# Gate and up matmuls between the two pairs of scores in TensorE's step

## What was changed

TensorE's step was: both pairs of scores, weighing, gate and up, lent bank. It becomes: first pair of scores, gate and up (in steps that have them), second pair, weighing, lent bank. The functions gate_up, weigh and lent_bank, all waits and the programs of the other engines are as before.

```diff
-                def scores(st):
+                def scores(st, hp):
 
                     par, qh, kb = st // (2 * JT), st // JT % 2, st % JT
-                    if st % (2 * JT) == 0:
+                    if st % (2 * JT) == 0 and hp == 0:
                         pe.wait_ge(stack_loaded[par], affine(it, 16 * NSTACK, 16 * NSTACK))
-                    for hp in range(2):
-                        if st or sg.carry:
-                            pe.wait_ge(s["exp_done"], affine(it, 2 * STEPS, 2 * st + hp - 1))
-                        for h in (2 * hp, 2 * hp + 1):
-                            last = M(ps[:, h, :], kst[par][:, h, kb * P:(kb + 1) * P],
-                                     qst[par][:, h, qh * QH:(qh + 1) * QH], start=True, stop=True)
-                        last.then_inc(s["scores_ready"], 1)
+                    if st or sg.carry:
+                        pe.wait_ge(s["exp_done"], affine(it, 2 * STEPS, 2 * st + hp - 1))
+                    for h in (2 * hp, 2 * hp + 1):
+                        last = M(ps[:, h, :], kst[par][:, h, kb * P:(kb + 1) * P],
+                                 qst[par][:, h, qh * QH:(qh + 1) * QH], start=True, stop=True)
+                    last.then_inc(s["scores_ready"], 1)
...
                 for st in range(STEPS):
-                    scores(st)
+                    scores(st, 0)
+                    if st in sg.gu:
+                        gate_up(sg.gu[st])
+                    scores(st, 1)
                     if st:
                         weigh(it, st - 1)
                     elif sg.carry:
                         weigh(it - 1, STEPS - 1)
-                    if st in sg.gu:
-                        gate_up(sg.gu[st])
                     for use in sg.at[st]:
                         lent_bank(use)
```

## The computation

```python
sc = (-einsum('bhqi,bhki->bhqk', q[..., :1], k[..., :1])
      + einsum('bhqc,bhkc->bhqk', q[..., 1:], k[..., 1:])) / dh ** 0.5
at = softmax(sc, axis=-1)
out = einsum('bhqk,bhkc->bhqc', at, vv)
...
gate = silu(einsum('th,eih->eti', xf, w_gate))      # I = 352, E = 8, top 2
up = einsum('th,eih->eti', xf, w_up)
down = einsum('eti,ehi->eth', gate * up, w_down)
out = einsum('eth,te->th', down, combine)
```

## Baseline

| | before |
|---|---|
| time, median of 3 runs (lowest, highest) | 906.43 us (906.17, 908.23) |
| span of the profiled execution, first to last instruction | 903.9 us |
| PE busy (TensorE matmuls) | 765.8 us, 85% |
| ACT busy (ScalarE) | 584.6 us, 65% |
| DVE busy (VectorE) | 494.1 us, 55% |
| POOL busy (GpSimd) | 150.5 us, 17% |
| mean granted TensorE clock | 0.932 of full speed |

### Profiler output for the unedited kernel

One profiled execution on the slowest core, in us unless ns is written; L12 is line 12 of the kernel. 1 busy time (PEld: TensorE's weight loads), 2 busy tenths in 40 slices (PEclk: granted clock), 3 DMA queues, 4 the chain that ended last, 5 costly groups with the idle time before them and its releaser, 6 DMA issues.

```text
span 903.9 us, 14421 instructions
## 1 busy us (share of the span) xinstructions
PE 765.8 (85%) x4932; PEld 328.4 (36%) x4932; DVE 494.1 (55%) x1315; ACT 584.6 (65%) x684; POOL 150.5 (17%) x152
## 2 busy tenths in 40 slices
PE   1623998999749999799998999899998989999961
PEld 0310331222124445354453455444444444431211
DVE  7683266176215664456654565455663776527537
ACT  1312778877626786468765687566975767789850
POOL 7000006776000000000000000000000000057770
PEclk9955999999969999899998999989999989999985
DMA  3024302223412223221232223322234220132320
GB/s 105 26 74 184 158 29 75 93 90 105 155 63 78 80 97 115 100 97 55 96 120 104 81 86 99 119 80 73 86 107 131 96 70 11 51 94 77 97 76 23
DMA packets 39366, 80.31 MB, mean 89 GB/s; under 512 B 5152, under 2 KB 27680, under 8 KB 37024
## 3 DMA queue, kind: packets, MB, share of 16 engines
q1 hardware_dynamic: 35232, 71.42, 22.9%
q0 software_dynamic: 4096, 8.40, 3.1%
HBM read 54.63 MB, written 25.17 MB: 88 GB/s over the span
## 4 chain that ended last, share of the span: by engine, by line
PE 57%; DMA 15%; DVE 11%; POOL 7%; ACT 4%; issue 4%; SPq 3%; POOLq 0%; DVEq 0%
PE ps L1211 17%; PE ps L1228 16%; DMA vst<-v_aug 10%; PE ps L1276 10%; PE ps L1243 5%; PE ps L1148 4%; POOL v_all L453 3%; POOL xn_all L453 3%; ACT ex L522 3%; PE ps L1172 3%; DMA qk_parts<-partT 3%; SPq L331 2%; DVE xn_all L612 1%; PE ps L1178 1%; DMA qk_parts<-ex 1%
## 5 line engine op out<-in xcount | busy, mean ns | idle before, releaser
L522 ACT ACTIVATE ex<-ps 128x1024 f32<-128x1024 f32 x512 | 496.5, 1022 | 207.4 <-PE ps L1228 205.9
L1228 PE MATMUL ps<-qst,kst 128*128 128x512 bf16 x1024 | 279.4, 390 | 63.8 <-DMA vst<-v_aug 60.5
L1211 PE MATMUL ps<-ex,vst 128*9 128x512 f32 x2048 | 272.8, 605 | 4.3 <-DVE osb L1012 4.0
L1228 PEld LDWEIGHTS ps<-qst,kst 128*128 128x128 bf16 x1024 | 87.3, 100 | 208.9 <-ACT ex L522 88.7
L453 POOL DMA_INDIRECT xn_all<-expert_out,slot x32 | 31.7, 989 | 586.1 <-DMA expert_out<-ys_s 576.7
L1276 PE MATMUL ps<-xs_hi,w_hi 128*128 128x256 f32 (+1 forms) x234 | 77.0, 329 | 5.8 <-DVE xs_hi L1055 3.8
L1276 PEld LDWEIGHTS ps<-xs_hi,w_hi 128*128 128x128 f32 (+1 forms) x234 | 42.0, 180 | 106.9 <-issue 82.8
L1012 DVE COPY osb<-ps 128x512 f32<-128x512 f32 x32 | 22.1, 691 | 97.3 <-PE ps L1211 97.3
L1211 PEld LDWEIGHTS ps<-ex,vst 128*9 128x9 f32 x2048 | 30.4, 88 | 116.6 <-issue 107.0
L444 POOL DMA_INDIRECT expert_in<-xn_all,slot x64 | 64.1, 1001 | 42.1 <-DVE slot L832 22.9
L518 ACT ACTIVATE th<-ps 128x256 f32<-128x256 f32 (+1 forms) x117 | 44.9, 383 | 40.1 <-PE ps L1276 40.1
(11 more groups left out here) (185 smaller groups left out, 635.0 us busy)
## 6 DMA issues: line engine op xcount, KB each, us to landing
w_ex<-wpack SPq DMA_DIRECT2D x39, 544.0 KB, 3.3
kst<-qk_parts SPq DMA_DIRECT2D x16, 576.0 KB
qst<-qk_parts SPq DMA_DIRECT2D x48, 192.0 KB
qk_parts<-partT SPq DMA_DIRECT2D x42, 128.0 KB
xs_s<-expert_in SPq DMA_DIRECT2D x39, 128.0 KB, 3.4
expert_out<-ys_s SPq DMA_DIRECT2D x39, 128.0 KB, 1.7
expert_in<-w_ex SPq DMA_DIRECT2D x9, 512.0 KB, 7.5
v_aug<-vbuf SPq DMA_DIRECT2D x8, 288.0 KB, 2.5
```

Source lines behind the costliest of these rows:

```text
L522: A(ex[:, st % 2, 2 * hp:2 * hp + 2, :], ps[:, 2 * hp:2 * hp + 2, :], ACT.Exp, scale=DH ** -0.5, bias=SHIFT).then_inc(s["exp_done"], 1)
L1211: last = M(bank(O_BANK)[32 * h:32 * h + VA, :], vst[par][:, kb, h * VA:(h + 1) * VA], ex[:, st % 2, h, :], start=(kb == 0), stop=(kb == JT ...
L1228: last = M(ps[:, h, :], kst[par][:, h, kb * P:(kb + 1) * P], qst[par][:, h, qh * QH:(qh + 1) * QH], start=True, stop=True)
```

## Forecast, written ahead of the run

Took TensorE to bound the kernel between about 300 and 770 us. Waits of four full iterations and a short one make about 75 us, less some 1.5 us an iteration leaves about 66: 972 us; predicted 970, range 945 to 990.

## Measured

Change in run time: +8.5%.

| | before | after |
|---|---|---|
| time, median of 5 runs (lowest, highest) | 906.59 us (906.17, 908.23) | 985.18 us (977.42, 987.48) |
| ratio to before, 95% interval | | 1.0847 (1.0810 to 1.0884) |
| span of the profiled execution (its time) | 903.9 us | 975.4 us (977.42) |
| mean granted TensorE clock of it | 0.932 | 0.955 |

The kernel became 8.5% slower. The profiled execution is the shortest of the five; the other four took 983.99 to 987.48 us, at a mean clock of 0.944 to 0.948 instead of 0.955. What follows is read from the profiled one.

A forecast was written before the change was run, and what follows sets the result against it.

The forecast's parts named there:

- TensorE bounds the woven stage: Between about 300 and 770 us TensorE's slices stand at 90% busy or more; the stack's wait, some 60 us, the only long one.
- the exponentials' even spacing buys nothing: On ScalarE the evenly spaced exponentials bring no gain, since TensorE waits for none of them.
- h becomes late by 1.0 to 1.4 us in 11 of the 24 steps with gate and up: Gate matmul waits for VectorE's h, made behind the lent bank's reading; 13 to 14 us in a full iteration.
- The sum: Gate and up about 0.5 us behind the first score; waits about 75 us, leaving about 66 us, 972 us in all.
- In six steps more the fresh xs_lo is late by about 0.3 us: In six more of a full iteration's gate and up jobs, xs_lo comes about 0.3 us late, 2 us together.
- Some 1.5 us an iteration disappears in the wait for the stack: Of the added time, some 1.5 us an iteration vanishes in TensorE's wait for the stack, leaving about 66 us.
- The strongest way to the other side: VectorE reaches h before the lent reading ends, no wait forms, score waits shrink: 903 us; chance of faster 0.03.

## Review

### Why the time went up, and where the prediction stood

**Main cause: TensorE waits for VectorE's product h.** Each gate and up job needs h of the job two earlier. VectorE makes that h behind the reading of the lent bank, the PSUM bank which TensorE fills last in its step. Before, in the step read closely, gate and up started 1.93 us behind the first score and 0.26 us after h was done. Moved between the pairs they could start 0.24 us behind it, some 1.7 us earlier, while h stayed where it was, so TensorE waits: 63.6 us in 52 waits by the trace, against 1.2 us in one before; by the lengths of steps, 77.7 us in the 11 steps of each full iteration (10 in the short one) that this can hit. Six more steps of an iteration, right behind a new tile, wait for VectorE's fresh split of the tile (23.7 us), and the load at the start of an iteration gives back about as much (24.3). With VectorE's gate and h alone moved ahead of that reading, the kernel took 946.4 instead of 985.2 us, and these steps cost 14.9 us instead of 77.7; the same move in the kernel before changed nothing (0.9992). TensorE's order itself costs little: the 13 steps of a full iteration in which gate and up don't move, or move without a new wait, kept their length within 0.1 us in sum. With h early and the first third of each tile's gate and up put back behind the weighing, the rest still stood between the score pairs and the time was 915.7, 0.7% over before. For the first third no run separates its place from the wait for the fresh tile.

Point by point:

- *TensorE bounds the woven stage, and the exponentials' even spacing buys nothing.* It held: those 13 steps got no shorter, and TensorE's waits for exponentials were 1.2 us in all before and 1.8 after. The slices of the kernel before were not all 90% busy, though: some stood at 7 or 8 tenths, around the starts of iterations, where TensorE waited for the load.
- *h becomes late by 1.0 to 1.4 us in 11 of the 24 steps with gate and up.* The mechanism and the count held (52 waits recorded, 54 counted; a twelfth job of a full iteration also takes an h made one step earlier, but no reading of the lent bank stands ahead of that one). The size was low. A full iteration lost 15.9 to 17.5 us there, 1.4 to 1.6 a step, where 13 to 14 had been reckoned. The sum let the gate matmul start about 0.5 us behind the first score, and where nothing held it it started 0.24 behind; it left out the 0.13 us from h's end to the matmul's start; and in the second step of the last query block VectorE had first to wait for the weighing. That step lost 2.1 us in two full iterations and 3.7 in the two others, where the clock fell behind the wait (below).
- *In six steps more the fresh xs_lo is late by about 0.3 us, 2 us an iteration.* This term was mis-sized most: 4.8 to 4.9 us in a full iteration, 0.4 to 1.5 a step. By the list TensorE waits mainly for xs_hi, the first half of VectorE's split (18.0 us in 27 waits), which the sum took to be in time. In two of the six, at 1.2 to 1.5 us each, VectorE also comes to the new tile late, since its program has other work first. At the seventh tile of the fourth iteration it finishes the step before and splits the next weights: TensorE after the change had turned the rows at 473.90, and VectorE (timeline: start us, us, instruction) came to them at 474.92:

```profile
472.34 0.41 DVE L1098 SCALAR_TENSOR_TENSOR ga<-th,ps 128x256 f32<-128x256 f32 x1
472.79 0.42 DVE L1101 SCALAR_TENSOR_TENSOR hT<-ga,ps 128x256 f32<-128x256 f32 x1
473.12 1.22 DVE L723 TENSOR_TENSOR parts<-rest,parts 128x1024 bf16<-128x1024 f32 x1
474.26 0.28 DVE L1037 CAST w_hi<-w_ex 128x256 fp32r<-128x256 f32 x1
474.58 0.43 DVE L1039 TENSOR_TENSOR w_lo<-w_ex,w_hi 128x256 fp32r<-128x256 f32 x1
474.92 0.42 DVE L1055 CAST xs_hi<-ps 128x256 fp32r<-128x256 f32 x1
```

With VectorE's gate and h moved ahead, putting the first third of each tile's gate and up back behind the weighing took the time from 946.4 to 915.7.

- *Some 1.5 us an iteration disappears in the wait for the stack.* Mis-sized the other way: 5.4 to 6.6 us came back in a full iteration. Between 300 and 800 us the wait fell from 16.0 us (4 times) to 1.1 (twice); the rest goes with the clock, which fell behind the long wait (below). That longer steps give the load more time is argued, not tested by itself; it fits that less came back where the steps had grown less (1.3 us with gate and h alone moved ahead on VectorE).
- *972 us by the sum, 970 predicted with 945 to 990.* The profiled run took 977.4 and the median was 985.2, inside the range. In a full iteration the two kinds of waits cost 20.7 to 22.4 us where 15 to 16 had been reckoned, and 5.4 to 6.6 us came back where 1.5 had been, so the errors nearly cancelled: that the time came out so close is in part luck. The 8 us from the profiled run to the median lie in runs that left no trace, so what they are stays open.

The strongest way to the other side, that VectorE would reach h before the lent bank is read and no wait would form, did not come about: after the change VectorE stood idle 1.13 us until TensorE's transposes had filled the bank, read it, and made h behind that, and TensorE then waited 1.21 us for this h.

### What to carry to other kernels

Work of an engine that runs its program in order can gain from moving forward only as far as its producers are early. Before moving a consumer, find the producer's end in the timeline: here the slack was 0.26 us and the move some 1.7 us. Look also at what else the producing engine must do first by its own program order; moving that is often the change that has to come first. And a stretch that gets slower can shorten a wait for a load elsewhere, so the loss in the stretch and in the whole differ.

### What was not expected of the hardware

The wait for the stack, the loaded operands of an iteration, cost more than its own length. A window at the start of the fifth iteration, before: stretch, length, busy time of PE, PEld, DVE, ACT and POOL, granted clock, DMA share, GB/s; below it the scores of the first two steps.

```profile
478.00:484.00 6.00, 5.63 (x22) 1.48 (x26) 1.79 (x5) 2.35 (x3) 0.00 (x0) 0.54 0.25 96
...
478.37 1.88 PE L1228 MATMUL ps<-qst,kst 128*128 128x512 bf16 x4 [4.05 <-DMA vst<-v_aug]
...
482.49 1.54 PE L1228 MATMUL ps<-qst,kst 128*128 128x512 bf16 x4
```

After, the same place in the program:

```profile
508.00:512.00 4.00, 3.15 (x20) 0.94 (x18) 1.32 (x3) 2.08 (x3) 0.00 (x0) 1.00 0.46 147
...
509.01 1.04 PE L1227 MATMUL ps<-qst,kst 128*128 128x512 bf16 x4 [0.66 <-DMA vst<-v_aug]
...
511.22 0.60 PE L1227 MATMUL ps<-qst,kst 128*128 128x512 bf16 x2
```

Before, TensorE stood still for 4.05 us until 478.37, and the granted clock was at its lower level, 1.2 of 2.4 GHz, for most of 478 to 484 (0.54 on average): four score matmuls took 1.88 us there and 1.03 later. After, the wait was 0.66 us and the clock stayed at 1.00. By the lengths of steps this boundary gave back 5.8 us: 3.4 are the shorter wait, and 1.9 the first step, which took 4.12 us from its first score to the next step's before and 2.21 after.

A shorter wait is no guarantee, however. In each of the four full iterations after the change the gate matmul waits 1.85 us for h in the second step of the last query block. The wait and the weighing behind it in the third iteration and in the fourth, then windows behind the two waits:

```profile
360.05 0.35 PE L1275 MATMUL ps<-xs_hi,w_hi 128*96 128x256 f32 x1 [1.85 <-DVE hT L1101]
...
361.63 1.90 PE L1211 MATMUL ps<-ex,vst 128*9 128x512 f32 x8
...
484.95 0.35 PE L1275 MATMUL ps<-xs_hi,w_hi 128*96 128x256 f32 x1 [1.85 <-DVE hT L1101]
...
486.27 1.05 PE L1211 MATMUL ps<-ex,vst 128*9 128x512 f32 x8
...
361.00:364.00 3.00, 3.00 (x13) 0.67 (x12) 0.00 (x0) 1.29 (x2) 0.00 (x0) 0.50 0.26 82
486.00:489.00 3.00, 3.00 (x22) 1.02 (x24) 0.88 (x4) 1.92 (x3) 0.00 (x0) 1.00 0.25 80
```

In the third iteration, and again in the fifth, the clock fell to 0.50 behind this wait; in the fourth and the sixth it stayed at 1.00 behind the same wait. That is the difference between 3.7 and 2.1 us in this step. What decides it these traces don't show.

The Trainium skill, page "TensorE: Matmul & The Clock Gate", section "What's actually happening", says that the throttled state is the default and activity releases it. The trace agrees behind the stop of 4.05 us (0.54); behind the stops of 1.85 us it shows both levels.
